# Attention with top-64 selection: thresholds transposed in bf16, TensorE's chores behind the tallies, three of four final counts ahead of the Signs

## What was changed

The thresholds of a round are also written in bf16 (`x_half`), and TensorE transposes that copy with the bf16 identity. On TensorE the transposes move from the end of a round to the start of the next, followed by the first exponents and then two heads' scores, all ahead of the differences; the scores are no longer formed two heads ahead. The second exponents follow the fourth difference. On ScalarE the first Exp, the evacuation of the mix and three of the round's four final counts stand ahead of the eight Signs, and the fourth count behind the masks. VectorE masks two of the four final tiles before it copies the thresholds, and copies the scores after it.

```diff
--- before.py
+++ after.py
@@ -57,6 +57,7 @@
 QUARTER = GT // GUIDES
 
 MIX_LAG = 2
+FINAL_SPLIT = (((0, 1, 2), (3,)), ((4, 5, 6), (7,)), ((8, 9, 10), (11,)), ((12, 13, 14), (15,)))
 BANKS = 3
 QUAD = 4
 SIGNS = 3
@@ -128,13 +129,13 @@
         B = [sb(f"B{k}", [P, 2, GT]) for k in range(2)]
         AB = sb("AB", [P, 2, GT])
         sign = sb("sign", [P, SIGNS, 2 * TOK], BF16)
+        x_half = [sb(f"x_half{k}", [P, GT], BF16) for k in range(2)]
         x_rows = sb("x_rows", [M_ROWS, TOK], BF16)
         newton = sb("newton", [P, GT])
         product = sb("product", [P, GT])
         chord = sb("chord", [P, GT])
         stepped = sb("stepped", [P, 2, GT], BF16)
         square = sb("square", [P, GT])
-        started = sb("started", [P, GT], BF16)
         above = sb("above", [P, 2, GT], I32)
         below = sb("below", [P, 2, GT], I32)
         far = sb("far", [P, GT], I32)
@@ -741,9 +742,9 @@
 
                 pe.wait_ge(s_thr, GUIDES * i + r + 1)
                 pe.wait_ge(s_crd, GUIDES * i + r)
-                by_half = X[slot][:, 0, :].rearrange("p (n j) -> p n j", j=2)
+                by_half = x_half[slot % 2][:].rearrange("p (n j) -> p n j", j=2)
                 for jh in range(2):
-                    ins = nc.tensor.matmul(ps_xt[:, jh * P:jh * P + P], by_half[:, :, jh], ident[:], start=True, stop=True,
+                    ins = nc.tensor.matmul(ps_xt[:, jh * P:jh * P + P], by_half[:, :, jh], identb[:], start=True, stop=True,
                                            tile_position=(0, SPLITS))
                 ins.then_inc(s_xt, 1)
 
@@ -793,36 +794,44 @@
             def exponent_taken(b, p, u, g, n):
                 pe.wait_ge(s_PT, 16 * b + GH * g + n + 1)
 
-            def count_round(b, p, u, g, r, phase, first, second, last, middle):
+            def count_round(b, p, u, g, r, phase, first, second, middle):
 
 
 
                 i, slot = 2 * b + g, 2 * p + g
                 bank = [(phase + r + k) % BANKS for k in range(GH + 2)]
                 buf = [sign_buffer(phase, r, n) for n in range(GH)]
-                differences(i, u, g, r, 0, bank[0])
-                differences(i, u, g, r, 1, bank[1])
-                if last:
-                    exponent_taken(*last)
-                for n in (2, 3):
-                    differences(i, u, g, r, n, bank[n])
-                    tally(i, slot % 2, r, n - 2, buf[n - 2])
+                of_round = [k for k in range(GH + 2) if k not in (0, 5)]
+
+                def difference(n):
+                    differences(i, u, g, r, n, bank[of_round[n]])
+
+                def counted(n):
+                    tally(i, slot % 2, r, n, buf[n])
+
+                difference(0)
+                difference(1)
                 if first:
-                    exponents(*first, bank[4], False)
+                    exponent_taken(*first)
+                difference(2)
+                counted(0)
+                difference(3)
+                counted(1)
+                if second:
+                    exponents(*second, bank[5], False)
                 if middle:
                     middle()
-                for n in (4, 5):
-                    tally(i, slot % 2, r, n - 2, buf[n - 2])
-                    differences(i, u, g, r, n, bank[n + 1])
-                if first:
-                    exponent_taken(*first)
-                for n in (6, 7):
-                    differences(i, u, g, r, n, bank[n + 1])
-                    tally(i, slot % 2, r, n - 2, buf[n - 2])
+                counted(2)
+                difference(4)
+                counted(3)
+                difference(5)
                 if second:
-                    exponents(*second, bank[9], False)
-                for n in (6, 7):
-                    tally(i, slot % 2, r, n, buf[n])
+                    exponent_taken(*second)
+                difference(6)
+                counted(4)
+                difference(7)
+                for n in (5, 6, 7):
+                    counted(n)
 
             def mix(b, p, u, g, half):
 
@@ -887,11 +896,9 @@
             for g in range(2):
                 for n in range(GH):
                     scores(0, 0, g, n)
-            for n in range(2):
-                scores(1, 1, 0, n)
             for r in range(GUIDES):
                 transpose_thresholds(0, 0, r)
-                count_round(0, 0, 0, 0, r, BANKS - 1, None, None, None, None)
+                count_round(0, 0, 0, 0, r, BANKS - 1, None, None, None)
             transpose_thresholds(1, 1, 0)
 
             def batch(b, p, u, has):
@@ -907,24 +914,27 @@
 
                     for r in range(GUIDES):
                         first, second = lagged(2 * r), lagged(2 * r + 1)
-                        last = None
-                        if mixes and (r or has(-1)):
-                            last = earlier(mb, mp, mu, mg, 2 * r, MIX_LAG + 1, has(-1)) if r else None
-                        if mixes and r == 0 and has(-1):
-                            last = earlier(mb, mp, mu, mg, 0, MIX_LAG + 1, True)
                         middle = None
                         if r == 0 and mixes:
                             middle = lambda: sum_unsure(2 * mb + mg, 16 * (b + 1) + GH * g + 1 if has(1) else 16 * NB)
+                        if r:
+                            if guided:
+                                transpose_thresholds(2 * cb + cg, 2 * cp + cg, r)
+                        if first:
+                            exponents(*first, (phase + r) % BANKS, not guided)
+                        if has(1):
+                            for k in (2 * r, 2 * r + 1):
+                                scores(b + 1, (u + 1) % OPS, g, k, 2 * b + g - 1 if k == 2 and mixes else None)
                         if guided:
-                            count_round(cb, cp, cu, cg, r, phase, first, second, last, middle)
+                            count_round(cb, cp, cu, cg, r, phase, first, second, middle)
                         else:
-                            if first:
-                                exponents(*first, (phase + r + 4) % BANKS, True)
                             if middle:
                                 middle()
                             if second:
-                                exponents(*second, (phase + r + 9) % BANKS, True)
-
+                                exponents(*second, (phase + r + 5) % BANKS, True)
+
+                        if r == GUIDES - 1 and has(1):
+                            transpose_thresholds(2 * (b + 1) + g, 2 * (1 - p) + g, 0)
                         if has(2) and (g, r) == (0, 0):
                             transpose_tokens(b + 2)
                         if has(2) and (g, r) == (0, 1):
@@ -945,17 +955,6 @@
                             mix(b - 1, 1 - p, (u - 1) % OPS, g, 1)
                         if r == 2 and mixes:
                             mix(mb, mp, mu, mg, 0)
-                        if r < GUIDES - 1 and guided:
-                            transpose_thresholds(2 * cb + cg, 2 * cp + cg, r + 1)
-                        if r == GUIDES - 1 and has(1):
-                            transpose_thresholds(2 * (b + 1) + g, 2 * (1 - p) + g, 0)
-                        for k in (2 * r + 2, 2 * r + 3):
-                            if k < GH and has(1):
-                                scores(b + 1, (u + 1) % OPS, g, k, 2 * b + g - 1 if k == 2 and mixes else None)
-                            if k >= GH and g == 0 and has(1):
-                                scores(b + 1, (u + 1) % OPS, 1, k - GH)
-                            if k >= GH and g == 1 and has(2):
-                                scores(b + 2, (u + 2) % OPS, 0, k - GH)
 
             schedule(pe, batch)
             LAST = (NB - 1) % OPS
@@ -1088,19 +1087,22 @@
 
 
                 bank = [(phase + r + k) % BANKS for k in range(GH + 2)]
+                of_round = [k for k in range(GH + 2) if k not in (0, 5)]
+                counts = FINAL_SPLIT[r]
                 if i is not None:
                     evacuate_thresholds(i, r)
+                if first:
+                    exps(*first, bank[0])
+                if mixed:
+                    evacuate_mixed(*mixed)
+                if i_final is not None:
+                    for t in counts[0]:
+                        final_counts(i_final, final_slot, t)
                 for n in range(GH):
                     if i is not None:
-                        signs(i, r, n, sign_buffer(phase, r, n), bank[n if n < 4 else n + 1])
-                    if n == 3 and first:
-                        exps(*first, bank[4])
-                    if n == 3 and mixed:
-                        evacuate_mixed(*mixed)
-                    if n == 7 and second:
-                        exps(*second, bank[9])
-                    if n % 2 and i_final is not None:
-                        final_counts(i_final, final_slot, 4 * r + n // 2)
+                        signs(i, r, n, sign_buffer(phase, r, n), bank[of_round[n]])
```

(45 more changed lines are left out.)

## The program it belongs to

```python
x = x + tanh(g_xattn[0]) * xattn(layernorm(x), ctx, ctx)
x = x + tanh(g_ffn[0]) * ffn(layernorm(x))
# xattn, with Q, K, V the projections, reshaped to (b, 16, 256, 16)
scores = einsum('bhqd,bhkd->bhqk', Q, K) / sqrt(16)
topk_scores, topk_idx = top_k(scores, 64)
probs = softmax(topk_scores)
out = einsum('bhqk,bhqkd->bhqd', probs, V[topk_idx]) @ Wo.T + bo
```

## Where the time went without the edit

| | |
|---|---|
| time, median of 3 runs | 3871.35 us (3870.47 to 3872.51) |
| profiled execution | 3867.93 us, span 3866.1 us |
| TensorE matmul busy | 2799.0 us (72%) |
| VectorE busy | 2573.7 us (67%) |
| ScalarE busy | 2451.0 us (63%) |
| GpSimd busy | 944.5 us (24%) |
| mean granted clock of TensorE | 0.60 of 2.4 GHz |
| chain that ended last | VectorE 30%, TensorE 26%, ScalarE 22%, issue 18% |

### Its profile

The page is one execution under the profiler, slowest core; times in us unless marked ns, Lnnn a source line. Parts: engine busy times, 40 slices in busy tenths (PEclk is TensorE's granted clock), DMA queues, the critical chain, the costliest instruction groups (busy, mean ns, idle before and its releaser), DMA issues.

```text
span 3866.1 us, 77806 instructions
## 1 busy us (share of the span) xinstructions
PE 2799.0 (72%) x21264; PEld 1643.5 (43%) x21264; DVE 2573.7 (67%) x10537; ACT 2451.0 (63%) x6310; POOL 944.5 (24%) x1172
## 2 busy tenths in 40 slices
PE   3577767777767777776777777777777677776764
PEld 2344434444444444444444444444444444444432
DVE  2366666767666676767766766766666767667664
ACT  1466666666666666665666666666676566676673
POOL 5121222222212222222222212222222222222102
PEclk8555656556656556566556656565665556565555
DMA  4122221222321222221222222222222222221101
GB/s 71 23 37 40 51 42 36 51 44 42 53 43 36 50 46 42 53 44 35 51 44 42 54 42 40 50 41 44 53 47 45 40 41 51 45 47 30 32 21 39
DMA packets 452002, 168.16 MB, mean 43 GB/s; under 512 B 245617, under 2 KB 451441, under 8 KB 451521
## 3 DMA queue, kind: packets, MB, share of 16 engines
q1 hardware_dynamic: 451136, 162.38, 23.8%
q0 software_dynamic: 384, 0.33, 0.1%
HBM read 102.57 MB, written 59.24 MB: 42 GB/s over the span
## 4 chain that ended last, share of the span: by engine, by line
DVE 30%; PE 26%; ACT 22%; issue 18%; DVEq 1%; DMA 1%; POOL 1%; ACTq 1%; SPq 1%; POOLq 0%
ACT sign L1030 13%; ACT act_junk L1037 6%; PE ps_a L709 5%; PE ps_t L757 5%; DVE qs L1264 5%; PE ps_o L837 4%; PE ps_c L746 4%; DVE score_sb L1240 4%; DVE masked L1340 3%; PE ps_a L849 3%; PE ps_s L735 2%; ACT pT_sb L1057 2%; DVE following L1346 2%; PE ps_c L767 1%; DVE X L1317 1%
## 5 line engine op out<-in xcount | busy, mean ns | idle before, releaser
L1030 ACT ACTIVATE sign<-ps_t 128x512 bf16<-128x512 f32 x2048 | 1124.1, 614 | 671.9 <-PE ps_t L757 671.9
L757 PE MATMUL ps_t<-qs,ks 104*128 104x256 bf16 x4096 | 966.9, 374 | 458.7 <-DVE qs L1264 458.7
L1240 DVE TENSOR_SCALAR_CACHE_REDUCE score_sb<-ps_s 128x256 f32<-128x256 f32 x1024 | 388.8, 417 | 486.7 <-PE ps_s L735 475.8
L767 PE MATMUL ps_c<-ones_b,sign 128*128 128x1 bf16 x8192 | 565.5, 173 | 189.2 <-ACT sign L1030 188.2
L767 PEld LDWEIGHTS ps_c<-ones_b,sign 128*128 128x128 bf16 x8192 | 424.2, 110 | 625.3 <-ACT sign L1030 597.6
L757 PEld LDWEIGHTS ps_t<-qs,ks 104*128 104x128 bf16 x4096 | 356.5, 113 | 645.9 <-DVE qs L1264 558.8
L1037 ACT ACTIVATE act_junk<-score_sb,X 128x256 int8<-128x256 f32 x1024 | 550.2, 537 | 3.2 <-DVE following L1337 3.2
L1340 DVE SCALAR_TENSOR_TENSOR masked<-score_sb,X 128x256 f32<-128x256 f32 x1024 | 539.3, 587 | 12.4 <-DVE x_res L1497 7.5
L1048 ACT ACTIVATE unfit<-score_sb,thr 128x256 bf16<-128x256 f32 x1024 | 445.0, 544 | 67.6 <-DVEq L1444 58.7
L746 PE MATMUL ps_c<-ident,X 128*8 128x128 f32 x1024 | 221.3, 359 | 281.3 <-DVE X L1317 196.1
L789 PE MATMUL ps_t<-dropb,unfit 128*128 128x128 bf16 x2048 | 399.9, 297 | 0.0
(11 more groups left out here) (165 smaller groups left out, 4294.9 us busy)
## 6 DMA issues: line engine op xcount, KB each, us to landing
rows<-q_scr SPq DMA_DIRECT2D x192, 128.0 KB, 5.1
rows<-k_scr SPq DMA_DIRECT2D x192, 128.0 KB, 4.9
o_scr<-o_sb SPq DMA_DIRECT2D x128, 128.0 KB, 4.7
q_scr<-split SPq DMA_DIRECT2D x32, 384.0 KB, 2.7
k_scr<-split SPq DMA_DIRECT2D x32, 384.0 KB, 2.8
x_in<-in_x SPq DMA_DIRECT2D x32, 256.0 KB, 3.8
ctx_sb<-in_ctx SPq DMA_DIRECT2D x32, 256.0 KB, 3.9
v_scr<-proj SPq DMA_DIRECT2D x32, 256.0 KB, 3.0
```

The costliest lines, as they stand in the source:

```text
L757: ins = nc.tensor.matmul(ps_t[:, bank, kc * TOK:(kc + 1) * TOK], ks[u][0:M_ROWS, h, 8 * kc:8 * kc + 8, :].rearrange("d j t -> d (j t)"), q ...
L767: ins = nc.tensor.matmul(ps_cnt[par][:, 2 * n + jh:2 * n + jh + 1], sign[:, buf, kc * TOK + jh * P:kc * TOK + jh * P + P], ones_b[:], star ...
L1030: nc.scalar.activation(sign[:, buf, :], ps_t[:, bank, :], ACT.Sign).then_inc(s_G, 1)
L1240: ins = nc.vector.tensor_scalar(score_sb[:, slot, t, :], ps_s[:, n % 2, jh * TOK:(jh + 1) * TOK], 0.0, None, ALU.add, ALU.max, accum_out=m ...
```

## On the chip

Run time went down by 4.0%.

The changed kernel takes 3714.66 us (median of 4 runs, 3714.01 to 3718.14) against 3870.91 us before: a ratio of 0.9599 (95% interval 0.9582 to 0.9616), 156 us or 4.0% less. The prediction was 3670 us, range 3520 to 3830 us.

A forecast was written before the change was run, and what follows sets the result against it. A loop of latencies, no engine full, sets the pace; 0.7 us ahead of and 2 us behind the first Sign save about 2.7 us where it closes, 0.8 us mean over 256 rounds: 205 us, giving 3670 us, range 3520 to 3830.

The forecast's parts named there:

- Loop of latencies, no engine full: Each round, 14.1 us, is paced by a loop from thresholds through transposes, x_rows, qs, differences, Signs and tallies to the update.
- bf16 transposes 0.2 us for 1.02 us; copy into qs no longer 1.1 us late: Ahead of the first Sign: transposes fall from 1.02 to 0.2 us; the copy's wait behind score copies, about 1.1 us, goes.
- First Sign 0.7 us earlier in every round: From transposes to first Sign: some 3.2 us instead of 3.91 us, the idle stretch refilled by exponents, one Exp, three counts.
- 2 us less behind the first Sign: Signs lose four counts and one Exp, 2.5 us; second exponents and banks give back some 0.5 us; 2 us remain.
- TensorE's chores stay between tallies and transposes: On TensorE, the chores were to keep their place in each round, behind the tallies and ahead of the next transposes.
- Where the chores outlast the update, nothing more is gained: In rounds where TensorE's chores end after the update, no further gain; the round shown had TensorE idle 4.05 us awaiting it.
- The last rounds are held by VectorE: In rounds with rounding chores and the last one, with final thresholds, VectorE is nearly full, so not every round closes there.
- The clock stays at its lower level for more of the time: The granted clock would be at its lower level more of the time; no separate size given.
- The strongest way to the slower side: Exponents, scores and three counts arrive serially before the first Sign, tallies TensorE-bound at low clock: 0.3 us more a round, 3950 us.

## Review

### Why the prediction was right, and where a step failed

The time was inside the range and on the side forecast: 3714.7 us against 3670 us predicted, 156 us gained against 205 us, 0.61 us a round against 0.8 us. That the number came so near is in part luck. The sum lacked two terms of opposite sign: 85 us lost by the place of some transposes on TensorE, and 21 us gained once at the start. With these transposes behind the chores, as the prediction described the kernel, the rounds gained 7.28 us an item or 0.91 us each.

**The main cause.** Of the 156 us, some 135 come from the rounds. Each of the four rounds of a half is a loop of latencies: transposes on TensorE, x_rows on ScalarE, the copy into qs on VectorE, differences, Signs, tallies, update. The change shortened it from the transposes to the last Sign. In the second round of the second half, whose update and not a chore closes the loop, this stretch went from 9.4 to 7.7 us and the period from 13.68 to 11.63 us (from copy into qs to copy into qs; 13.08 to 11.49 us from transposes to transposes). Two things did it together. The copy into qs follows x_rows at once (0.14 instead of 0.88 us behind it) and the transposes are cheaper (0.28 instead of 0.60 us), and the time so freed ahead of the first Sign holds an Exp and three counts that used to stand among the Signs, whose stretch fell from some 6.1 to 4.8 us. ScalarE's idle time ahead of the Signs fell from 672 to 38 us; ahead of the Exps and the counts it rose from 10 to 209 us.

**Gained once, at the start: 21 us.** Before, the scores formed two heads ahead made TensorE wait 20.2 us for GpSimd's copy of the second item's keys before the first round could begin. The first copy into qs starts at 94.8 us in the trace after and at 115.6 us in the trace before.

**The parts do not add.** In the kernel before, bf16 transposes alone gained 13 us, and VectorE's new order alone 32 us. Taken out of the changed kernel, bf16 cost 89 us, the counts' new place 43 us and VectorE's order 263 us. VectorE's order costs so much there because the scores had been moved behind the exponents on TensorE: with the score copies first again, the copy into qs stood 1.3 to 2.0 us behind x_rows in seven of eight rounds, against 0.14 to 0.22 us. Some of the 263 us is GpSimd's, as one masking in the second round of the second half then stood still behind its copy (3.81 against 1.14 us). So the order on VectorE is a condition of the gain, not a share of it.

Point by point:

- *Loop of latencies, no engine full.* Right: TensorE was 72% busy before and is 71% busy now, and the time fell where the loop's links became shorter.
- *bf16 transposes 0.2 us for 1.02 us; copy into qs no longer 1.1 us late.* Right in mechanism; the transposes took 0.28 to 0.42 us against 0.60 to 1.02 us before, the shorter times where the granted clock was full, and the gap between x_rows and the copy fell from between 0.88 and 1.22 us to between 0.14 and 0.22 us in seven of the eight rounds of an item (in the eighth, at a change of halves, it is above 3 us in both).
- *First Sign 0.7 us earlier in every round.* Mis-sized. The round read, with 3.91 us from transposes to first Sign, was of the slower kind: two of the eight had 3.91 us and now 3.34 and 3.43 us; three had 3.06 to 3.17 us and did not move, and one became 0.3 us longer. Exp and counts fill what is freed. With the counts put back among the Signs the first one came after 2.48 instead of 3.17 us.
- *2 us less behind the first Sign.* Mis-sized: the Signs' stretch lost 1.7 us in four rounds and 0.7 to 1.0 us in four, 1.3 us as a mean. Putting the counts back cost only 43 us, as it also brought the first Sign forward and made one round, the fourth of the first half, 1.05 us shorter.
- *TensorE's chores stay between tallies and transposes.* This step failed. It holds for three rounds of four; in the fourth the changed order puts the transposes, which open the next half, ahead of the chores. In the last round of an item TensorE then stood idle for 4.09 us waiting for VectorE's start of the next half and its reading of the last counts, with 6.4 us of value projection queued behind, and that round took 19.36 instead of 17.11 us. With these transposes put back behind the chores and nothing else changed, the kernel took 3629.2 us: 85 us had been lost to this order, more than the prediction missed by.
- *Where the chores outlast the update, nothing more is gained.* Not borne out. The chores stand behind the tallies in TensorE's queue, so an earlier last tally moves them forward too. The third rounds, with a projection and a mix of some 5 us behind the tallies, gained 1.0 us each from transposes to transposes, against 1.6 us in the round that the update closes. Their last Sign ended 1.7 and 1.5 us earlier behind the transposes (means), and the rest went where the chores took longer: from last tally to next transposes 4.94 instead of 4.19 us in the one, 4.64 instead of 4.18 us in the other. So the update did not decide what a third round gained; part of the gain was given back in chores that ran at the lower clock (see the point on the clock).
- *The last rounds are held by VectorE.* Partly. The fourth round of the first half became slower, 15.12 against 14.47 us, and stayed so (15.05 us) with the transposes behind the chores. VectorE's update began 2.22 us after the last tally there, against 1.13 us. In VectorE's order the first step of the final thresholds, which needs the sixteenth count, stands ahead of the update, and that count had moved behind the masks; VectorE's wait for counts doubled, from 26 to 53 us over 1800 us of the traces. With all counts ahead of the masks again the round took 14.07 us and the update began after 0.64 us. The two traces and this run agree on it; that count alone was not moved.
- *The clock stays at its lower level for more of the time.* Wrong as a mean: 0.610 granted against 0.600. But where the full clock falls matters. In a third round before, the granted clock was at half (1.2 GHz) through the Signs and rose during the chores (0.70 over two microseconds, then 1.0), and the mix took 1.07 us; in the same round of another item after, it was full (2.4 GHz) among the Signs and back at half for most of the chores: projection 3.76 against 3.53 us, mix 1.94 against 1.07 us. That is typical of the third round of the first half: over 22 items the medians went from 3.43 to 3.76 us and from 1.07 to 1.92 us, and the last tally and the next transposes moved apart by 1.15 us. For these chores, then, the prediction was right, though it was wrong on the mean.
- *The strongest way to the slower side*, Exp, exponents and counts arriving one behind another ahead of the first Sign, did not come about. One kernel did go to the slower side, 3977.5 us with VectorE's old order kept, but by another way: the first Sign waited for the late copy into qs, with the counts already done.

### What to carry to other kernels

Read a loop of latencies by the kind of round, and over several kinds: fp32 instead of bf16 transposes made one third round 0.1 us longer and the other 0.7 us, as the mix in their chores ran 0.8 us faster in the one and 0.8 us slower in the other with the granted clock. Parts worth 13 and 32 us alone were needed for a gain of 156 us. Look at the start of the kernel too: a loop that is read in its steady state doesn't show the 20 us that work for the second item held up the first. When an instruction moves in an in-order queue, look in every round at what now stands behind it: transposes that could not start yet held up 6.4 us of work that could. The same goes for work moved off the critical stretch: a count put behind the masks was the last thing that another engine waited for.

### What the runs showed of the hardware

A VectorE instruction can stand still until a copy of GpSimd has ended. A masking (128x256, two inputs in SBUF, usually 0.48 us) took 3.81 us in 8 of 1024 cases in the kernel before, in 27 with the score copies moved alone, in 19 with VectorE's old order kept in the changed kernel, and in none in the changed kernel. Each time it ended 0.27 or 0.28 us behind a GpSimd copy of 96x4096 bf16 that takes 3.6 to 3.8 us. The 128x16 scaling that starts x_half takes 0.15 us in the fourth round of the first half, but 2.44 us as a median in the last round of an item (1.88 us before). In one of them it took 2.45 us and ended at 1897.49 us, with such a copy (from 1893.86 us, 3.59 us long). The four MAX8 just ahead of it, within that copy's time, took their usual 1.4 us. The Trainium skill, page "GPSIMD Engine Reference", section "Specifications", says that GpSimd's SBUF interfaces are shared with VectorE, with contention for VectorE instructions in a two-port mode or with two SBUF inputs. By that rule the traces agree: 3.81 us for the one with two inputs, and never over 0.43 us for a MAX8, with one. The scaling has one input too, and no run here shows in which mode it ran. With nothing but the score copies moved, 27 maskings met such a copy instead of 8.

The granted clock changed between full and half within single rounds, and its mean over a profiled execution moved only between 0.591 and 0.638 over all eight kernels; the kernels with the lowest and the highest were neither the fastest nor the slowest. The two fp32 transposes took 0.60 us at full clock and 1.02 us at half, the bf16 ones 0.28 and 0.37 us.
